# Last routing steps, gated tiles and last down products of a transformer layer at other places in the instruction order

## The diff under test

The steps of the last two pairs move: the last pair's exponentials from g = 33 to 32, its first routing half from 34 to 33 and its positions from 35 to 34; the positions of the last pair but one from 30 to 31. VectorE's `add_shared` (the gating of a finished chunk) now stands ahead of the routing, the experts' steps and the combination in its `point`; the first `down` of a chunk waits for each gated tile by itself. The last block's `gu`, `gu_h` and `gu_l` are made in two halves of tokens, and the down products of the last two blocks run in another order, in which the first tile of the last block comes after two tiles of the block before it.

```diff
     def first_route_at(g):
-        return [PR - 1] if g == TAIL else [PR - 2] if g == TAIL - 5 else [n for n in pairs_at(g, 12) if n < PR - 2]
+        return [PR - 1] if g == TAIL - 1 else [PR - 2] if g == TAIL - 5 else [n for n in pairs_at(g, 12) if n < PR - 2]
 
     def positions_at(g):
-        return [PR - 1] if g == TAIL + 1 else [PR - 2] if g == TAIL - 4 else [n for n in pairs_at(g, 14) if n < PR - 2]
+        return [PR - 1] if g == TAIL else [PR - 2] if g == TAIL - 3 else [n for n in pairs_at(g, 14) if n < PR - 2]
+
+    def exps_at(g):
+        return [PR - 1] if g == TAIL - 2 else [n for n in pairs_at(g, 9) if n < PR - 1] or ([0] if g == 0 else [])
...
         def _(eng):  # tensor
-                if j == 0:
-                    ge(eng, s_tmp, QC * c)
                 for q in range(QC):
+                    if j == 0 and c:
+                        eng.wait_ge(s_tmp, QC * (c - 1) + q + 1)
...
+            def last_downs():
+                eng.wait_ge(s_guh, NS - 1)
+                eng.wait_ge(s_gul, NS - 1)
+                for n, q in ((0, 0), (0, 1), (1, 0), (1, 1), (0, 2), (1, 2), (0, 3), (1, 3)):
+                    at = NS - 2 + n
+                    if n == 1:
+                        eng.wait_ge(s_guh, NS + q // 2)
+                        eng.wait_ge(s_gul, NS + q // 2)
+                    for m, (g, w) in enumerate(((gu_h, w_h), (gu_h, w_l), (gu_l, w_h))):
+                        mm = eng.matmul(acc[q][:], g[:, at % 2, q * P:(q + 1) * P], w[:, SLOT[at], 2 * D:3 * D],
+                                        start=False, stop=(n == 1 and m == 2))
+                    if n == 1:
                         mm.then_inc(s_dq, 1)
...
-                if n >= 1:
+                if 1 <= n < NS - 1:
                     down(n - 1)
                 point(PTS * n + 2)
-            down(NS - 1)
+            last_downs()
...
         def _(eng):  # scalar
-                for n in pairs_at(g, 9) or ([0] if g == 0 else []):
+                for n in exps_at(g):
                     exps(n)
...
         def _(eng):  # vector, in point(g)
+                if g % (PTS * FT) == 2 and g > 2:
+                    add_shared(g // (PTS * FT) - 1)
                 for n in first_route_at(g):
                     route_first(n)
                 for n in positions_at(g):
...
                 for h in halves_at(g):
                     combine(h // 2, h % 2)
-                if g % (PTS * FT) == 2 and g > 2:
-                    add_shared(g // (PTS * FT) - 1)
...
-                eng.tensor_tensor(gu[:], sil[:], ps_u[:], ALU.mult).then_inc(s_gu, 1)
+                halves = [slice(0, HALF)] if n < NS - 1 else [slice(0, HALF // 2), slice(HALF // 2, HALF)]
+                for cols in halves:
+                    eng.tensor_tensor(gu[:, cols], sil[:, cols], ps_u[:, cols], ALU.mult).then_inc(s_gu, 1)
                 point(PTS * n + 1)
-                eng.wait_ge(s_guh, n + 1)
                 ge(eng, s_dn, n - 1)
-                eng.tensor_tensor(gu_l[:, n % 2], gu[:], gu_h[:, n % 2].bitcast(F32), ALU.subtract)\
-                    .then_inc(s_gul, 1)
+                for half, cols in enumerate(halves):
+                    eng.wait_ge(s_guh, n + 1 + half)
+                    eng.tensor_tensor(gu_l[:, n % 2, cols], gu[:, cols], gu_h[:, n % 2, cols].bitcast(F32), ALU.subtract)\
+                        .then_inc(s_gul, 1)
```

More of the change, by code:

```diff
@@ L1777, in down @@
                                         start=(j == 0 and m == 0), stop=(j == FT - 1 and m == 2))
-                    if n == NS - 1:
+                mm.then_inc(s_dn, 1)
+            def last_downs():
[10 more added lines that the diff above has]
+                    if n == 1:
                         mm.then_inc(s_dq, 1)
-                if n < NS - 1:
-                    mm.then_inc(s_dn, 1)
             def expert(e, stage):
@@ L1952, in _ @@
                 point(PTS * n)
-                eng.wait_ge(s_gu, n + 1)
                 ge(eng, s_dn, n - 1)
-                eng.activation(gu_h[:, n % 2], gu[:], ACT.Copy).then_inc(s_guh, 1)
+                for half in range(1 if n < NS - 1 else 2):
+                    cols = slice(0, HALF) if n < NS - 1 else slice(half * HALF // 2, (half + 1) * HALF // 2)
+                    eng.wait_ge(s_gu, n + 1 + half)
+                    eng.activation(gu_h[:, n % 2, cols], gu[:, cols], ACT.Copy).then_inc(s_guh, 1)
                 point(PTS * n + 1)
```

## What the kernel has to compute

```python
x = x + ga * attention(h, ...)                    # 2 x 1024 tokens of 512, 16 heads
h = layernorm(x) * (1 + cb) + sb
# feed-forward: 32 routed experts (4 a token, at most 64 tokens each) and a shared one
probs = softmax(h @ Wr); topw, topi = top_k(probs, 4); topw = topw / topw.sum(-1)
shared = silu(h @ Wsg) * (h @ Wsu) @ Wsd
shared = shared * sigmoid(h @ Wse)
pos = position of each (token, choice) among those of its expert, in order of tokens
xe[expert, pos] += h[token]                       # only where pos < 64
ye = (silu(xe @ Wg) * (xe @ Wu)) @ Wd
out = x + gb * (shared + sum over the 4 choices of topw * ye[expert, pos])
```

## The kernel as it stood

| what | us |
|---|---|
| median of 3 timed runs | 1261.88 (1261.22 to 1263.33) |
| profiled execution, its time | 1265.94 |
| its span in the trace | 1264.1 |
| PE busy in the span | 1216.8 (96%) |
| DVE busy in the span | 743.2 (59%) |

### One profiled run, no edit

The page is one execution under the profiler, slowest core; times in us unless marked ns, Lnnn a source line. Parts: engine busy times, 40 slices in busy tenths (PEclk is TensorE's granted clock), DMA queues, the critical chain, the costliest instruction groups (busy, mean ns, idle before and its releaser), DMA issues. The chain is left out here.

```text
span 1264.1 us, 17344 instructions
## 1 busy us (share of the span) xinstructions
PE 1216.8 (96%) x6120; PEld 759.2 (60%) x6120; DVE 743.2 (59%) x1371; ACT 537.8 (43%) x919; POOL 569.7 (45%) x429
## 2 busy tenths in 40 slices
PE   6997999999999999999998999999999999999997
PEld 3775554555555555554447888776656556668776
DVE  6646666666666666666777877752222132225987
ACT  3521555555555555555654545322222122222342
POOL 1131566666666666666751353461111111117771
PEclk8997999999999999999997999999999999999899
DMA  7622223332333222222425583419988789945550
GB/s 277 239 59 67 61 68 76 77 77 69 76 77 77 69 64 58 50 60 70 132 76 179 197 263 121 175 35 369 336 337 323 274 323 390 348 160 184 185 190 34
DMA packets 75837, 199.18 MB, mean 158 GB/s; under 512 B 22726, under 2 KB 31302, under 8 KB 70888
## 3 DMA queue, kind: packets, MB, share of 16 engines
q1 hardware_dynamic: 55928, 112.82, 29.3%
q0 software_dynamic: 19824, 85.26, 18.7%
HBM read 156.56 MB, written 41.16 MB: 156 GB/s over the span
## 5 line engine op out<-in xcount | busy, mean ns | idle before, releaser
L884 POOL TENSOR_TENSOR acc<-probs 128x1024 f32<-128x1024 f32 x126 | 298.3, 2386 | 186.9 <-PE ps_o L986 186.1
L1137 DVE TENSOR_REDUCE mx<-ps_s 128x1 f32<-128x512 f32 x496 | 308.4, 682 | 95.1 <-PE ps_s L936 93.5
L1093 ACT ACTIVATE probs<-ps_t 128x512 f32<-128x512 f32 x512 | 271.3, 599 | 153.1 <-PE ps_t L956 136.4
L936 PE MATMUL ps_s<-stack 96*128 96x512 f32 x496 | 207.4, 432 | 6.4 <-DVE part L1128 5.1
L956 PE MATMUL ps_t<-stack 98*128 98x512 f32 x512 | 207.8, 417 | 3.9 <-ACT probs L1093 3.0
L936 PEld LDWEIGHTS ps_s<-stack 96*128 96x128 f32 x496 | 92.7, 192 | 94.3 <-DVE mx L1137 52.3
L956 PEld LDWEIGHTS ps_t<-stack 98*128 98x128 f32 x512 | 96.8, 191 | 71.6 <-ACT probs L1093 41.6
L967 PE MATMUL ps_o<-probs,v_all 128*32 128x512 f32 x1024 | 136.4, 605 | 0.0
L2242 DVE TENSOR_TENSOR gu<-sil,ps_up 128x512 f32<-128x512 f32 x44 | 30.1, 684 | 130.1 <-PE ps_up L1762 107.1
L1638 POOL DMA_INDIRECT xe_d<-h,slot_i x64 | 72.0, 1125 | 60.3 <-DVE slot_i L2084 43.0
L1955 ACT ACTIVATE gu_h<-gu 128x512 fp32r<-128x512 f32 x44 | 27.8, 631 | 149.5 <-DVE gu L2242 149.5
(11 more groups left out here) (301 smaller groups left out, 1966.0 us busy)
## 6 DMA issues: line engine op xcount, KB each, us to landing
e_gu<-in_wgu POOLq DMA_DIRECT2D x15, 2816.0 KB, 10.4
ws_raw<-in_wsh SPq DMA_DIRECT2D x35, 768.0 KB, 5.9
stack<-part SPq DMA_DIRECT2D x176, 128.0 KB, 2.4
e_da<-in_wd_a POOLq DMA_DIRECT2D x16, 1024.0 KB, 6.4
e_db<-in_wd_b POOLq DMA_DIRECT2D x16, 384.0 KB, 7.8
x_sb<-in_x SPq DMA_DIRECT2D x16, 256.0 KB, 4.5
wm<-in_wmod SPq DMA_DIRECT2D x4, 1024.0 KB, 7.2
xe_d<-zero SPq DMA_DIRECT2D x16, 256.0 KB, 9.1
```

The source lines that it names most:

```text
L884: eng.tensor_tensor(acc[:, hd, :], old, new, ALU.add).then_inc(s_add[hd], 1)
L936: eng.matmul(bank(what), stack[u % SLOTS3][0:STACK, hd, qt * P:(qt + 1) * P], stack[u % SLOTS3][0:STACK, 2 + hd, cc * HALF:(cc + 1) * HALF ...
L1093: eng.activation(probs[:, (QT * u + kt) % RING, hd, cc * HALF:(cc + 1) * HALF], ps_t[tile % BANKS][:], ACT.Exp, scale=SCALE).then_inc(s_ex, 1)
L1137: eng.tensor_reduce(mx[:, u % 2, at, cc:cc + 1], bank(("S", u, m)), AX.X, ALU.max)\
```

## Measured

Change in run time: +0.44%.

The changed kernel took 1266.63 us (median of 10 runs, 1264.12 to 1271.11), the kernel before, run beside it, 1261.71 us (1258.69 to 1265.58). The ratio is 1.0044, 95% interval 1.0031 to 1.0058: slower by 5.5 us (3.9 to 7.3) as worked out from the ratio; the two medians by themselves are 4.9 us apart.

The account below looks back on a forecast made before the run. From 680 us on it took TensorE to bound the loop. Sum: 1261.9 - 4.3 (routing) - 0.3 (gated tiles, g = 101) + 4.5 (g = 68) - 1.2 (end) = 1260.6 us, range 1256.2 to 1263.4.

Parts of the forecast that it names:

- The loss: At g = 68: expert's two copies into e_ht come after gatings and sums, TensorE waits, then a slow stretch: plus 4.5 us.
- the gains: Routing minus 4.3 us, gated tiles at g = 101 minus 0.3 us, end of the kernel minus 1.2 us.
- the routing's gain: Last pair's scatter starts up to 4.3 us sooner, first expert moves by that: minus 4.3 us.
- a gain of 0.3 us: At g = 101: TensorE's 2.8 us wait for gated tiles goes, but VectorE's amount of work stays: minus 0.3 us.
- At the end: VectorE's last eight operations wait for the 9th down matmul, not the 15th of 24: minus 1.2 us.

## Afterwards

### Why the prediction was wrong

It forecast no clear change, 1260.6 us, by a loss and gains that nearly cancel; measured were 5.5 us more than before. The loss was right in size, and most of the gains were not there.

The main cause of the slowdown is VectorE's order at g = 68. Four gatings and three sums now stand ahead of two copies into e_ht that TensorE needs one set of 12 gate matmuls later, some 3 us after its transposes. The copies ended 5.8 us after the gating had begun, TensorE waited 2.8 us, and the granted clock then averaged 0.55 over 3.5 us, most of that time at the lower of its two levels, 1.2 GHz. The prediction put this at 4.5 us; block 23, the block of the shared expert in which it falls, grew by 4.45 us in the trace. With only that order put back in the changed kernel, its time was that of the kernel before (ratio 1.0007, 0.9992 to 1.0022), and with only that order changed in the kernel before it was 4.8 us slower (2.6 to 7.1). The wait and its price were foreseen; that the price was met so closely is partly luck, since in that last kernel a wait of the same 2.8 us made block 23 5.84 us longer, with a longer slow stretch.

The step that failed was the routing's gain: "The first expert moves by that, still with a wait and a slow stretch: minus 4.3 us." The first half of it came true: the 2.6 us wait for the mask of the last pair but one went with its slow stretch, TensorE reached block 13 6.1 us earlier against block 10, and GpSimd's last scatter was issued 4.7 us earlier by the same measure. But the prediction took the time from the last issue to the expert's first matmul as fixed, and it is not. What also came earlier were the stores and loads of `res` (the tile in which a chunk's output is added up), 2 MB between the first two chunks, and the shared weights behind them. In the kernel before, their loads were issued just as the last scatter was (852.84 and 852.92 us); in the changed kernel the loads, at 843.68, came ahead of the last scatters, the last of them issued at 845.33. The last scatter then took 6.6 us to land after GpSimd had finished, and not 3.1, and the gain was 1.0 us. The six traces with this traffic in its old place fall into two groups: where the loads were issued within 0.1 us of the last scatter, it landed 3.1 and 3.3 us after GpSimd had finished, and where they led it by 1.4 to 1.7 us, 5.5 to 6.6 us after. With the routing moved alone the gain was 1.3 us in the trace and 1.8 us (0.3 to 3.4) in the time; with that traffic four blocks later as well, the scatter landed after 2.2 us, the wait for the tokens fell to 1.1 us, its slow stretch went, and the kernel took 7.1 us less than before (4.5 to 9.6). That this traffic held the scatter up is shown by this; which part of it did, the 2 MB or the weights issued directly behind, is not. The Trainium skill, page "DMA: Bandwidth & Descriptors", section "Queues, rings and completion order", says that each DMA engine takes turns between the queues it has work for, a packet at a time. The later landing beside another queue's bulk loads agrees with that; no run here shows the turns themselves.

At g = 101 the prediction gave a gain of 0.3 us, because VectorE sets the pace there. The reason was right and the sign was not: the stretch took 0.84 us longer, and 1.02 us with only g = 101, the waits tile by tile and the end changed. TensorE did get past its 2.8 us wait for gated tiles and stood 5.5 us earlier at block 35; it then waited 2.9 us for gu_l of block 34, which VectorE makes only after combination work and the sums of the gated tiles, had a slow stretch there (clock 0.63 over 4.6 us), and at block 36 was back to within 0.3 us of where it had been. The wait was moved by one block, not removed.

At the end it gave 1.2 us; 0.57 were measured, the same in all three kernels that have that part. TensorE waited 0.6 us there for the first half of gu_l, because VectorE still had combination work when the last up product was ready. The prediction had TensorE's matmul count set that place.

Put together for the traces: 4.45 + 0.84 - 0.99 - 0.57 = +3.7 us from block 10 to the last tiles, just under the 3.9 to 7.3 us of the timed runs. The predicted sum for these was -1.3 us, and of the 5.0 us between the two, 3.3 are the routing's, 1.1 those of g = 101 and 0.6 the end's. The 1.8 us between the traces' 3.7 and the timed 5.5 us stay unexplained.

### What to carry to other kernels

Work put ahead of a short step in an engine's order costs what waits for that step, not what the work itself takes: look for the reader of the step that is pushed back, and how soon it comes. When a stage is made to start earlier, list what else starts earlier with it on the queues; a transfer that was clear of its neighbours may now meet them. A wait taken from an engine that is not the slowest of its stretch can come back at its next meeting with the slower one, as one block later here, so look one block on before counting it.

### What the runs showed of the hardware that I had not expected

A wait of the same length need not cost the same. In the kernel before, and in it with only the order at g = 68 changed, TensorE's 2.6 us wait for the mask was followed by a stretch with a mean clock of 0.60 over 4.3 us. With only the order at g = 101, the waits tile by tile and the end changed, the same 2.6 us wait was followed by a clock of 1.00 (818.2 to 822.5 us), and block 11 came 1.6 us earlier. That did not make it faster: the loads of `res` were issued 1.4 us ahead of the scatter's last issue (847.93 against 849.35 us), where before both came together (852.84 and 852.92), GpSimd waited 5.5 us for the scatter to land and not 3.1, and block 15 began 1.1 us later against block 10. So the first expert's start differed by a microsecond between kernels whose routing steps stand at the same places, and it went with how the scatter met that traffic.

The waits for `gu_l` of block 34 show the same of the clock. In the changed kernel a wait of 2.9 us was followed by a clock of 0.63 over 4.6 us. With only the gating at g = 68 put back, a wait of 3.0 us at the same place was followed by 1.00 over 5.1 us, and the slow stretch came behind the next wait, of 2.2 us (0.65 over 4.7 us).
